# Rows of three heads of eight brought by DMA instead of two, in a four-layer graph network

## The diff under test

Head 4 joins heads 2 and 6 in DMA_HEADS, so in each batch GpSimd copies 40 rows rather than 48 or 49, and SyncE's queue brings 24 rather than 16 or 15. There are three semaphores for the rows that come by DMA. The store of the preceding batch's second half of the output still follows the row of unit 6, and what waited for the last head's semaphore still waits for head 6's. The two groups of stacking DMAs for the queries of a later tile pair, which followed the rows of heads 2 and 6 in tiles 2 and 4, now follow those of heads 2 and 4.

```diff
-    DMA_HEADS = (2, 6)
+    DMA_HEADS = (2, 4, 6)
...
-        row_in = [tally(f"row_in{i}", 16 * dma_rows(i, UNITS)) for i in range(2)]
+        row_in = [tally(f"row_in{i}", 16 * dma_rows(i, UNITS)) for i in range(len(DMA_HEADS))]
...
                         sp.dma_start(row[:, n % ROW_SLOTS, :], adj_sided[t % 2][:, bass.ds(shift[i], N)])\
                             .then_inc(row_in[i].sem, 16)
-                        if n == DMA_HEADS[1] and b > 0:
+                        if n == DMA_HEADS[-1] and b > 0:
                             store(b - 1, 1)
-                        if t in (2, 4):
+                        if t in (2, 4) and i < 2:
...
-                sp.wait_ge(row_in[1].sem, row_in[1].at(b, 16 * dma_rows(1, H * (NT - 1))))
+                sp.wait_ge(row_in[-1].sem, row_in[-1].at(b, 16 * dma_rows(len(DMA_HEADS) - 1, H * (NT - 1))))
...
-                    pool.wait_ge(row_in[1].sem, row_in[1].at(b, 16 * dma_rows(1, H * (t - 1))))
+                    pool.wait_ge(row_in[-1].sem, row_in[-1].at(b, 16 * dma_rows(len(DMA_HEADS) - 1, H * (t - 1))))
```

## The program it belongs to

```python
q = (h @ W_q.T).reshape(b, n, H, HD).transpose(0, 2, 1, 3)     # k, v likewise
edge_bias = jnp.einsum('bij,h->bhij', edge, W_e[:, 0])         # edge = adj
scores = jnp.einsum('bhid,bhjd->bhij', q, k) / math.sqrt(HD) + edge_bias
scores = jnp.where(adj_mask[:, None], scores, -jnp.inf)        # adj_mask = adj
attn = jax.nn.softmax(scores, axis=-1)
out = jnp.einsum('bhij,bhjd->bhid', attn, v)
out = out.transpose(0, 2, 1, 3).reshape(b, n, D)
return out @ W_o.T
```

## The kernel as it stood

| what | value |
|---|---|
| time, median of 3 runs | 4633.41 us (4633.41 to 4636.54) |
| the profiled execution: its own time, its span | 4633.51 us, 4631.7 us |
| busy, share of the span | TensorE 98%, VectorE 74%, ScalarE 62%, GpSimd 56% |
| the chain that ended last | TensorE 89%, VectorE 5%, ScalarE 1%, GpSimd 1% |
| GpSimd copy of a row (L599) | 784 times, 1040 ns each |
| DMA of a row (L436) | 240 times, 512.0 KB each, median 3.0 us from issue to landing |
| VectorE idle before `add_max`, released by GpSimd's copy | 40.5 us in 43 waits |
| busy in 685 to 715 us, mid-attention | TensorE 30.00, VectorE 28.68, ScalarE 28.35, GpSimd 28.59 us of 30.00 |
| GpSimd's three steps for one tile | 3.65, 2.40 and 2.40 us |
| VectorE's `add_max`, its copy to `pT` | 1275 ns, 687 ns |
| from the V step of turn 12 to that of turn 15, batch 0; batch 3 | 6.23 us; 6.10 us |

### Its profile

One profiled execution on the slowest core, in us unless ns is written; L12 is line 12 of the kernel. 1 busy time (PEld: TensorE's weight loads), 2 busy tenths in 40 slices (PEclk: granted clock), 3 DMA queues, 4 the chain that ended last, 5 costly groups with the idle time before them and its releaser, 6 DMA issues.

```text
span 4631.7 us, 109967 instructions
## 1 busy us (share of the span) xinstructions
PE 4548.6 (98%) x43776; PEld 3832.7 (83%) x43776; DVE 3417.2 (74%) x6647; ACT 2870.7 (62%) x5895; POOL 2591.3 (56%) x2533
## 2 busy tenths in 40 slices
PE   7999999999999999999999999999999999999998
PEld 5888888888888888888888888888788887988887
DVE  6859677596876958769597695966859678596784
ACT  6739467394773837648386483855838558394682
POOL 6548275482844728447294572935629366392652
PEclk8999999999999999999999999999999999999999
DMA  5132041320413204132141321314213042230410
GB/s 161 58 91 88 10 140 49 92 88 10 142 47 101 79 16 141 42 101 81 27 133 38 109 80 39 118 33 117 72 47 115 29 121 68 54 112 24 126 54 10
DMA packets 199981, 354.47 MB, mean 77 GB/s; under 512 B 26416, under 2 KB 127536, under 8 KB 199472
## 3 DMA queue, kind: packets, MB, share of 16 engines
q1 hardware_dynamic: 199472, 347.45, 24.4%
HBM read 104.08 MB, written 16.78 MB: 26 GB/s over the span
## 4 chain that ended last, share of the span: by engine, by line
PE 89%; DVE 5%; SPq 2%; ACT 1%; POOL 1%; issue 1%; DMA 1%; DVEq 0%; ACTq 0%; POOLq 0%
PE psum L1332 21%; PE psum L1309 11%; PE psum L1204 10%; PE psum L1268 10%; PE psum L1205 10%; PE psum L1206 10%; PE psum L1371 5%; PE psum L1277 2%; PE psum L1232 2%; PE psum L1254 2%; PE psum L1395 2%; PE psum L1212 1%; PE psum L1412 1%; PE psum L1317 1%; SPq L407 1%
## 5 line engine op out<-in xcount | busy, mean ns | idle before, releaser
L970 DVE CUSTOM_DVE_ANT_0 row<-psum,row,we_neg 128x1024 f32<-128x1024 f32 x1024 | 1304.7, 1275 | 66.1 <-POOL row L599 40.5
L734 ACT ACTIVATE row<-row,neg_max 128x1024 f32<-128x1024 f32 x1024 | 1174.7, 1147 | 23.0 <-DVE neg_max L970 22.3
L1332 PE MATMUL psum<-ident,row 128*128 128x128 f32 x8192 | 1092.0, 277 | 18.2 <-ACT row L734 18.1
L1332 PEld LDWEIGHTS psum<-ident,row 128*128 128x128 f32 x8192 | 911.3, 140 | 206.6 <-issue 95.2
L599 POOL COPY row<-adj_sided 128x1024 f32 x784 | 795.6, 1040 | 151.1 <-PE psum L1332 143.2
L991 DVE COPY pT<-psum 128x512 f32<-128x512 f32 x1024 | 703.9, 687 | 110.9 <-PE psum L1332 110.2
L1268 PE MATMUL psum<-ks,qs 96*128 96x512 f32 x2048 | 730.5, 438 | 23.8 <-DMA qs<-q_lo 21.4
L749 ACT ACTIVATE pT<-psum 128x512 f32<-128x512 f32 x1024 | 599.9, 586 | 130.8 <-PE psum L1332 130.8
L1204 PE MATMUL psum<-z_lo,adjT_hi 128*128 128x256 f32 x2048 | 596.0, 291 | 0.0
L509 POOL TENSOR_SCALAR var_e<-mv 128x4 f32<-128x4 f32 x192 | 44.2, 230 | 958.0 <-DVE mv L943 951.4
L1206 PE MATMUL psum<-z_hi,adjT_lo 128*128 128x256 f32 x2048 | 579.7, 283 | 0.0
(11 more groups left out here) (155 smaller groups left out, 8137.7 us busy)
## 6 DMA issues: line engine op xcount, KB each, us to landing
row<-adj_sided SPq DMA_DIRECT2D x240, 512.0 KB, 3.0
adj_n<-in_adj_dram SPq DMA_DIRECT2D x64, 1024.0 KB, 7.3
x<-in_x_dram SPq DMA_DIRECT2D x32, 1024.0 KB, 6.0
ks<-k_hi SPq DMA_DIRECT2D x256, 128.0 KB, 2.6
qs<-q_hi SPq DMA_DIRECT2D x512, 64.0 KB, 2.5
ks<-k_lo SPq DMA_DIRECT2D x128, 128.0 KB, 2.6
qs<-q_lo SPq DMA_DIRECT2D x256, 64.0 KB, 2.1
out_dram<-y_out SPq DMA_DIRECT2D x32, 512.0 KB, 4.4
```

What stands on the lines that cost most here:

```text
L734: nc.scalar.activation(row[:, u % ROW_SLOTS, :], row[:, u % ROW_SLOTS, :], ACT.Exp, scale=-1.0, bias=neg_max[:, u:u + 1], accum_out=row_su ...
L970: nc.vector.tensor_tensor_reduce(row[:, n % ROW_SLOTS, :], score_pair(n), row[:, n % ROW_SLOTS, :], we_neg[:, n % H:n % H + 1], 3e38, ALU. ...
L1332: last = nc.tensor.transpose(pT_bank(k)[:, i * P:(i + 1) * P], row[:, u % ROW_SLOTS, j * P:(j + 1) * P], ident)
```

## A guess before measuring

The prediction took TensorE to bound the kernel. From 4633.4 us it took 14.5 us for unit 12's late row and added 2.5 us for unit 4's DMA, giving 4621.4 us; it predicted 4621.5 us, range 4610 to 4634 us.

## Measured

The edit hardly moved the run time (-0.22%).

| | before | after |
|---|---|---|
| median of 13 runs each | 4635.24 us | 4625.47 us |
| ratio | 1 | 0.9978, 95% interval 0.997 to 0.9986 |
| GpSimd busy | 2591.3 us | 2472.1 us |
| rows by DMA, in all (in each batch) | 240 (15) | 368 (23) |
| VectorE waits for a row from GpSimd | 40.5 us, 43 times | 1.3 us, 5 times |

What follows compares the result with a forecast made beforehand.

Steps and rivals of the forecast that it cites:

- A copy less on GpSimd is worth nothing in mid-attention: Mid-attention: TensorE is busy without a gap while GpSimd, VectorE and ScalarE have a little room, so fewer GpSimd copies gain nothing.
- TensorE loses time at unit 12, 0.91 us a batch: Early in each batch, GpSimd's late row of unit 12 delays TensorE; DMA should remove this, 14.5 us in 16 batches.
- The DMA for unit 4 lands late and costs TensorE 0.15 us a batch: At unit 4, the row lands at 632.86 us, VectorE takes it at 632.00 us; TensorE's cost is 2.5 us in all.
- Most of VectorE's delay at unit 4 is idle time that it has anyway before unit 8: Units 4 to 8: VectorE is held up some 0.9 us, mostly existing idle time; TensorE's share is 0.15 us a batch.
- Stacking DMAs ahead of head 4's rows in tiles 2 and 4 cost nothing: Tiles 2 and 4: head 4's row, issued behind six stacking DMAs, is still about 3 us ahead of use; no cost.
- The sum: Whole kernel: 4633.4 us less 14.5 us at unit 12 plus 2.5 us at unit 4 gives 4621.4 us.
- The rival: Follow-up experiments: each copy less relieves GpSimd or what it shares with VectorE; one moved row -1.2 us, six -7.4; no chance given.

## Looking back

### Why the prediction was right, and which terms were too small

A unit here is one head's 128 query rows, eight units to a tile; its row is the adjacency that VectorE's `add_max` (L970) adds to its scores, and TensorE transposes the result. The main cause of the gain: the row of unit 12, the fifth unit of tile 1, came late from GpSimd in every batch, and the change brings it by DMA. TensorE, which bounds the kernel, lost 1.03 us a batch at units 12 and 13, 16.5 us in all, and this loss is gone. With the DMA for that one row alone and everything else of head 4 left to GpSimd, the kernel was 15.1 us faster (4618.66 against 4633.71 us).

- **A copy less on GpSimd is worth nothing in mid-attention.** Right. With six rows of head 4 by DMA in each batch, but not those of units 4 and 12, the time was 4633.26 us against 4633.71 us. GpSimd had 89 us less of copies, and its waits for free slots grew by as much.
- **TensorE loses time at unit 12, 0.91 us a batch.** The mechanism was right, the size a little small. It was read from three batches with losses of 1.20, 0.70 and 0.83 us. Apart from batch 0, the trace has two kinds of batch: in ten, GpSimd starts its first step for tile 1 at 9.1 us of the attention, VectorE waits 1.44 us for unit 12 and TensorE loses 1.2 us; in five it starts at 8.6 us, the wait is some 1.05 us and the loss 0.7 us. The sample held one of the common kind in three; what the change brings back at units 12 and 13 is 1.03 us in the mean of 16. The term was 14.5 us and measured 16.5 us.
- **The DMA for unit 4 lands late and costs TensorE 0.15 us a batch.** Right in kind, too small in size: 0.26 us, 4.2 us in all instead of 2.5 us. The landing was forecast from one row at 0.9 us behind need. In fact the wait of VectorE ranged over the batches from nothing to 1.58 us, and TensorE lost whatever went beyond some 0.67 us: waits of 0.48, 0.73, 1.05 and 1.46 us cost 0.00, 0.06, 0.38 and 0.79 us. A mean wait would have hidden this, as only the long ones cost. With unit 4 left to GpSimd and the other seven rows by DMA, the time was 4615.69 us, 18.0 us faster than before against 9.8 us for the full change; the transposes then show no loss at unit 4.
- **Most of VectorE's delay at unit 4 is idle time that it has anyway before unit 8, so that TensorE feels little of it.** Half right. VectorE's mean wait at unit 8 did fall from 0.62 to 0.08 us. But what spares TensorE is the 0.67 us at unit 4 itself. What goes beyond is lost there, and VectorE's later slack does not give it back: the transposes stay 0.26 us later, on the mean, from unit 4 to unit 11.
- **Stacking DMAs ahead of head 4's rows in tiles 2 and 4 cost nothing.** Right: from unit 13 to unit 63 the transposes moved by 0.02 us.
- **The sum.** 12.0 us of gain was forecast (14.5 less 2.5) and 9.8 us measured. The terms as the traces have them are 16.5 less 4.2, and less 1.1 us for a later start, 11.2 us of gain; the interval of the medians, 6.5 to 13.9 us, holds both this and the forecast. The later start, 0.07 us a batch, is almost wholly batch 8, whose first transposes came 1.56 us late: TensorE had waited 1.93 us for a stacking DMA of the queries, and then its granted clock was 0.5 (1.2 instead of 2.4 GHz) for 3.4 us. It is not tied to unit 4: with unit 12's row alone by DMA the same happened in batch 7, with a wait of 2.75 us, 3.4 us at 0.5 and a start 1.17 us late. In the kernel before, and in the three other kernels that were profiled, the clock was never at 0.5 between 60 and 4550 us. Each trace is one execution, so whether the change makes this more frequent is not shown.

The rival, that GpSimd and VectorE get in each other's way so that each copy less speeds up both, has no sign in the trace: `add_max` took 1275 ns before and 1274 ns after, GpSimd's copy 1040 and 1042 ns. Before, the 711 `add_max` that ran while GpSimd was busy (over 95% of their time) took 1275 ns on the mean, and so did the 85 that ran while it was idle. The Trainium skill's page "SBUF — State Buffer", section "Summary: rules for kernel authors", says that the two block each other where VectorE runs in a 2-port mode or reads two SBUF inputs while GpSimd reads SBUF; `add_max` reads one operand from PSUM and one from SBUF, so the case of two SBUF inputs is not its own, and these durations, with which that rule agrees, show no blocking to relieve.

One gain was hidden. With the row of unit 4 alone by DMA the kernel was 4.7 us faster (ratio 0.9991, interval 0.9982 to 1.0; the trace has 4.6 us), though that row arrives late: GpSimd, one copy shorter, starts its work for tile 1 half a microsecond sooner in most batches, so that unit 12 is less late, and the time lost at unit 4 comes off the wait at unit 12. In the full change both reliefs are worthless, since unit 12 is no longer late at all, and only the cost at unit 4 is left. So the parts do not add up: -4.7 and -15.1 us alone, -9.8 us together (-8.2 us against the same 21 runs before).

### What to carry to other kernels

Where the bounding engine runs without a gap, look for the few places where a helper's work is late and move that item alone: one row in 64 brought 15.1 us, six others brought nothing, and one more, the row of unit 4, sent to a queue that was busy just then, cost some of it back. Before moving work to a DMA, put the issue time plus the landing time as the trace shows it at that very spot beside the moment of need, and do so for every batch: here a late arrival cost nothing up to the slack of 0.67 us and in full beyond it. A median to landing (3.0 us before, 3.1 us after) says little about a place where it is 3.8 to 5.2 us behind other traffic.

### What the runs showed that was not expected

- The row of unit 4 landed between 11.5 and 12.8 us after the batch's first V product in batches 1 to 15 of the changed kernel, while in the kernel before VectorE took that unit at 11.2 us: it was issued at 7.0 to 8.9 us and took 3.8 to 5.2 us, against a median of 3.1 us for all rows. Stacking DMAs and a store went out on the same queue just ahead of it; that they are what stretched it was not tried.
- Apart from batch 0, the start of a batch falls into two kinds in the kernel before, half a microsecond apart in GpSimd's first step for tile 1, and with it goes whether unit 12 costs 1.2 or 0.7 us. The same batch can be of either kind: with the six other rows of head 4 by DMA, batches 2 and 13 turned early and lost 0.54 and 0.52 us less at units 12 and 13, and batch 11 turned late and lost 0.57 us more. With unit 4's row off GpSimd all but one or two batches are of the early kind.
- TensorE's clock fell to half at the start of one batch in two of the five kernels with rows of head 4 by DMA, each time behind a wait of 1.9 to 2.8 us for a stacking DMA, and the batch started 1.2 to 1.6 us late.
